# Attention score columns by TensorE during the counting, the first weights split there, and one exponential a tile in attention

**Profiler page.** The page is one execution under the profiler, slowest core; times in us unless marked ns, Lnnn a source line. Parts: engine busy times, 40 slices in busy tenths (PEclk is TensorE's granted clock), DMA queues, the critical chain, the costliest instruction groups (busy, mean ns, idle before and its releaser), DMA issues. The chain is left out here.

```text
span 1828.3 us, 25387 instructions
## 1 busy us (share of the span) xinstructions
PE 1389.7 (76%) x7380; PEld 1212.9 (66%) x7381; DVE 1212.2 (66%) x2319; ACT 617.3 (34%) x962; POOL 294.9 (16%) x328
## 2 busy tenths in 40 slices
PE   2777896609695994999999998499995516687875
PEld 1234662308595894999998998399995315577775
DVE  7897877455999985687887887333222579454452
ACT  2011110221121125678888886332220300142331
POOL 2001111024536000000000000300000220244443
PEclk9557995569897996999999999699997655798998
DMA  5000000554232329552122111761103221245442
GB/s 143 11 18 22 22 25 28 137 155 123 78 122 66 97 77 209 139 156 70 49 76 69 49 49 28 211 176 53 51 26 86 84 72 51 75 150 191 163 148 71
DMA packets 79843, 165.78 MB, mean 91 GB/s; under 512 B 15936, under 2 KB 44860, under 8 KB 78268
## 3 DMA queue, kind: packets, MB, share of 16 engines
q1 hardware_dynamic: 55112, 109.19, 20.7%
q10 hardware_dynamic: 18656, 32.59, 6.4%
q0 software_dynamic: 6000, 23.05, 3.8%
HBM read 121.25 MB, written 49.99 MB: 94 GB/s over the span
## 5 line engine op out<-in xcount | busy, mean ns | idle before, releaser
L1083 PE MATMUL at_acc<-at_h,at_q 125*125 (+1 forms) x2400 | 403.8, 331 | 52.6 <-DVE at_q L1031 30.4
L1083 PEld LDWEIGHTS at_acc<-at_h,at_q 125*125 125x125 f32 x2400 | 397.1, 190 | 59.3 <-issue 44.2
L800 DVE CUSTOM_DVE_ANT_0 pj_junk<-pj_as_bc,far 125x1250 bf16<-125x1250 f32 x120 | 220.3, 1898 | 19.3 <-DMA pj_as_bc<-as_dram 19.3
L1027 DVE TENSOR_TENSOR at_e<-at_e 125x1250 f32<-125x1250 f32 x120 | 174.7, 1455 | 75.2 <-ACT at_e L972 69.0
L1031 DVE SCALAR_TENSOR_TENSOR at_q<-at_e,at_cntt 125x1250 f32<-125x1250 f32 x120 | 175.4, 1461 | 15.6 <-PE at_acc L1083 3.4
L971 ACT ACTIVATE at_e<-at_d_bc,src_score 125x1250 f32<-125x1250 f32 x120 | 162.1, 1351 | 54.7 <-DVE at_q L1031 46.2
L339 PE MATMUL ps_c<-b1h,a1h 125*128 x476 | 140.7, 377 | 36.5 <-DVE b1h L489 23.2
L972 ACT ACTIVATE at_e<-at_d_bc,src_score 125x1250 f32<-125x1250 f32 x120 | 160.2, 1335 | 0.0
L339 PEld LDWEIGHTS ps_c<-b1h,a1h 125*128 x476 | 47.6, 104 | 127.4 <-issue 118.6
L489 DVE TENSOR_SCALAR b1h<-cols,col_t 125x313 f16 x476 | 117.0, 308 | 0.0
L1135 POOL TENSOR_TENSOR mx_w_lo<-mx_w,mx_w_hi 128x768 fp32r<-128x768 f32 x9 | 17.8, 1986 | 591.0 <-ACT mx_w_hi L1184 591.0
(11 more groups left out here) (293 smaller groups left out, 2479.5 us busy)
## 6 DMA issues: line engine op xcount, KB each, us to landing
ex_w<-in_w_dram SPq DMA_DIRECT2D x16, 1152.0 KB, 6.6
at_d_bc<-dd_dram SPq DMA_DIRECT2D x12, 1093.8 KB
h_dram<-pj_ht ACTq DMA_DIRECT2D x30, 337.8 KB
agg_dram<-at_agg SPq DMA_DIRECT2D x12, 840.0 KB
mx_a_in<-agg_dram ACTq DMA_DIRECT2D x30, 336.0 KB
pj_w<-in_W_dram SPq DMA_DIRECT2D x18, 384.0 KB, 5.0
mx_w<-in_W_out_dram SPq DMA_DIRECT2D x18, 384.0 KB, 3.9
at_h<-h_dram ACTq DMA_DIRECT2D x2, 3377.5 KB
```

Source lines behind the costliest of these rows:

```text
L800: dve.tensor_tensor_reduce(out=junk[:, j % 2, :], in0=as_bc[:, h % 2, :], in1=far[:, j, :], scale=1.0, scalar=-3e38, op0=ALU.add, op1=ALU.max,
L1027: dve.tensor_tensor(e[:, i % EB, 0, :], e[:, i % EB, 0, :], e[:, i % EB, 1, :], ALU.max).then_inc(greater, 1)
L1083: last = pe.matmul(acc[:, b, o * CH:(o + 1) * CH], q[:, i % QB, j * P:(j + 1) * P], hs, start=(i == 0 and o == 0), stop=(i == NT - 1), ski ...
```

**Timings so far.**

| what | before |
|---|---|
| median of three runs | 1828.81 us |
| the profiled execution's own time | 1830.03 us |
| its span | 1828.3 us |
| TensorE busy | 1389.7 us (76%), 7380 matmuls |
| VectorE busy | 1212.2 us (66%) |
| ScalarE busy | 617.3 us (34%) |
| GpSimd busy | 294.9 us (16%) |
| granted TensorE clock, mean | 0.845 |

**Reference program.**

```python
# N = 1250 nodes, 40000 edges and N self loops, D = 768, H = 4 heads of C = 192, L = 3 layers
x1 = relu(layernorm(x) @ W_ah + b_ah)
for W, a_s, a_d, b in layers:                       # all three read the same x1
    h = (x1 @ W).reshape(N, H, C)
    as_n, ad_n = (h * a_s).sum(-1), (h * a_d).sum(-1)
    e = leaky_relu(as_n[src] + ad_n[dst], 0.2)
    p = exp(e - segment_max(e, dst)[dst])
    alpha = p / (segment_sum(p, dst)[dst] + 1e-16)
    xs.append(relu(segment_sum(alpha[:, :, None] * h[src], dst).reshape(N, H * C) + b))
x = x + relu(concatenate(xs, 1) @ W_out + b_out)
x = x + expert_mlp(layernorm(x))                    # 8 experts, gate by top_k of the scores
```

**Modification.** During the layer norm's ten buckets TensorE transposes the 18 chunks (128 rows) of the three layers' W, ScalarE evicts them, and TensorE multiplies them by a table that holds the attention vectors head by head; the sums are the score columns of all layers. In the last buckets TensorE computes the scores of all layers at once, and ScalarE and VectorE split the first layer's W. The projection no longer computes columns or scores, GpSimd no longer works there, and VectorE makes the low parts of the later layers' W. The first two broadcasts of scores are loaded by the transposition stage. In attention VectorE forms the larger exponent first (the source score times 0.8 added to one row, then the larger of that and the other), ScalarE takes one exponential in place, and the sums rotate over eight PSUM banks instead of five. Loops over registers there and in the projection are written out.

```diff
+                def turn_chunk(m):
+                    slot, count = ring_slot(KD + m)
+                    pe.wait_ge(w_in[slot], count)
+                    if m:
+                        sum_chunk(m - 1)
+                    else:
+                        pe.wait_ge(a_placed, 1)
+                    for c in range(KD):
+                        last = pe.transpose(acc[:, c // 4, c % 4 * 128:(c % 4 + 1) * 128], w[:, slot, c * 128:(c + 1) * 128], ident[:, :])
+                    last.then_inc(w_turned, 1)
+                def sum_chunk(m):
+                    pe.wait_ge(wt_made, m + 1)
+                    heads = a_heads.rearrange("p (s l) f -> p s l f", s=2)[:, :, m // KD, :]
+                    for c in range(KD):
+                        last = pe.matmul(wa_sums[:, m * 2 * H:(m + 1) * 2 * H], wt[:, m % 2, c, :], heads[:, :, c * H:(c + 1) * H],
+                                         start=(c == 0), stop=(c == KD - 1), skip_group_check=True)
+                    last.then_inc(wa_summed, 1)
+                def seek_scores(nb):
+                    pe.wait_ge(x1_lo_made, NBLK * KD + 2)
+                    for c in range(KD):
+                        for x_part, a_part in ((x1_hi, wa_hi), (x1_hi, wa_lo), (x1_lo, wa_hi)):
+                            last = pe.matmul(score_rows(nb), a_part[:, c, :, :].rearrange("p l s -> p (l s)"),
+                                             x_part[:, c, nb * BLK:(nb + 1) * BLK], start=(c == 0 and x_part is x1_hi and a_part is wa_hi),
+                                             stop=(c == KD - 1 and x_part is x1_lo))
+                    last.then_inc(rows_full, 1)
...
+                for b2 in range(LN_PAIRS):
                     spans = load_spans(pe, b2)
                     for k in range(2):
+                        if b2:
+                            turn_chunk(4 * b2 - 2 + k)
                         ln["turn_tile"](pe, b2, k, ident)
                     for k in range(2):
                         bucket(b2, k, spans[k])
+                        turn_chunk(4 * b2 + k)
+                sum_chunk(CHUNKS - 1)
+                pe.wait_ge(wa_made, 1)
                 pe.wait_ge(padded, 2)
                 pe.wait_ge(w_lo_made, KD)
...
+                for b2 in range(REST, NB // 2):
                     spans = load_spans(pe, b2)
                     for k in range(2):
                         bucket(b2, k, spans[k])
+                        after = 2 * (b2 - REST) + k
+                        if after < NBLK:
+                            seek_scores(after)
+                        elif after == NBLK:
+                            turn_scores()
...
+                def evict_chunk(m):
+                    act.wait_ge(w_turned, m + 1)
+                    if m >= 2:
+                        act.wait_ge(wa_summed, m - 1)
+                    act.activation(wt[:, m % 2, 0:4, :].rearrange("p c k -> p (c k)"), acc[:, 0, :], ACT.Copy)
+                    act.activation(wt[:, m % 2, 4:KD, :].rearrange("p c k -> p (c k)"), acc[:, 1, 0:256], ACT.Copy).then_inc(wt_made, 1)
+                def split_first(c):
+                    slot, count = ring_slot(KD + CHUNKS + c)
+                    act.wait_ge(w_in[slot], count)
+                    act.wait_ge(acc_full, NBLK * KD)
+                    act.activation(w_hi[:, c, :], w[:, slot, :], ACT.Copy).then_inc(w0_hi_made, 1)
...
                     for k in range(2):
                         copy_bucket(b2, k)
+                        after = 2 * (b2 - REST) + k
+                        if after < KD:
+                            split_first(after)
+                        if after == NBLK - 1:
+                            copy_rows()
...
+                def lower_first(c):
+                    slot, _ = ring_slot(KD + CHUNKS + c)
+                    dve.wait_ge(w0_hi_made, c + 1)
+                    dve.tensor_tensor(w_lo[:, c, :], w[:, slot, :], f32(w_hi[:, c, :]), ALU.subtract).then_inc(w0_lo_made, 1)
+                def keep_scores():
+                    dve.wait_ge(scores_turned, 1)
+                    turned = score_cols.rearrange("p (t l s) -> p l t s", t=NT, l=L)
+                    dve.tensor_scalar(src_score2[:, :, :, :], turned[:, :, :, 0:H], NEG_SLOPE, None, ALU.mult)
+                    dve.tensor_scalar(src_score[:, :, :, :], turned[:, :, :, 0:H], 1.0 - NEG_SLOPE, None, ALU.mult)
+                    dve.tensor_copy(dst_score[:, :, :, :], turned[:, :, :, H:2 * H])
+                for b2 in range(REST, NB // 2):
                     spans = load_spans(dve, b2)
                     for k in range(2):
                         mark(b2, k, spans[k])
-        return x1_hi, x1_lo
-def turn_counts(nc, sem, ident, cnt_dram, far, cntt_dram):
+                        after = 2 * (b2 - REST) + k
+                        if after < KD:
+                            lower_first(after)
+                        elif after == KD:
+                            keep_scores()
+        return x1_hi, x1_lo, w_hi, w_lo
...
+                for h in range(2):
+                    for r0, r1 in PARTS:
+                        sp.dma_start(as_bc[r0:r1, h, :], as_dram[h:h + 1, :].broadcast_to([r1 - r0, N])).then_inc(as_in[h], 16)
...
                 pool.memset(ht[:, :, :, C:CH], 1.0).then_inc(ones_made, 1)
-                for l in range(L):
-                    for c in range(KD):
-                        n = l * KD + c
-                        pool.wait_ge(w_in[n % RING], 16 * (n // RING + 1))
-                        if l:
-                            pool.wait_ge(a_in, 32 * (l + 1))
-                            pool.wait_ge(prod_used, n)
-                            pool.tensor_tensor(prod[:, :, :], w[:, n % RING:n % RING + 1, :].broadcast_to([128, 2, D]),
-                                               a_bc[:, :, :], ALU.mult).then_inc(prod_made, 1)
-                        pool.wait_ge(w_hi_made, n + 1)
-                        pool.tensor_tensor(w_lo[:, l % 2, c, :], w[:, n % RING, :], f32(w_hi[:, l % 2, c, :]),
-                                           ALU.subtract).then_inc(w_lo_made, 1)
             @block.scalar
...
-                def sum_first(c):
...
-                def sum_columns(l, c):
-                    dve.wait_ge(prod_made, (l - 1) * KD + c + 1)
-                    dve.tensor_reduce(wa[:, c, :], prod[:, :, :].rearrange("p a (h c) -> p (a h) c", h=H),
-                                      AX_X, ALU.add).then_inc(prod_used, 1)
...
+                def lower(n):
+                    l, c = n // KD + 1, n % KD
+                    dve.wait_ge(w_hi_made, n + 1)
+                    dve.tensor_tensor(w_lo[l % 2][:, c, :], w[:, n % RING, :], f32(w_hi[l % 2][:, c, :]), ALU.subtract
+                                      ).then_inc(w_lo_made, 1)
...
-                            c, late = divmod(h * NT + j + 1, EVERY)
-                            if l + 1 < L and not late and c <= KD:
-                                if c == 1:
-                                    dve.wait_ge(wa_made, l + 1)
-                                sum_columns(l + 1, c - 1)
-                                if c == KD:
-                                    split_columns(l + 1)
-                        if h == 0:
-                            keep_scores(l)
+                            c, late = divmod(h * NT + j - LOWER_FROM, LOWER_EVERY)
+                            if l + 1 < L and not late and 0 <= c < KD:
+                                lower(l * KD + c)
                     ad = dst_score[:, l, :, :]
...
-                dve.wait_ge(a_in, 32)
-                for c in range(KD):
-                    sum_first(c)
-                split_columns(0)
                 for l in range(L):
                     greatest(l)
...
-                                last = pe.transpose(st[:, i * 2 * H:(i + 1) * 2 * H], rows[:, i * P:(i + 1) * P],
-                                                    ident[0:2 * H, 0:2 * H])
-                            last.then_inc(scores_turned, 1)
-                        if more and t == AHEAD:
-                            seek_scores(l + 1)
-                        if not more and t in DD_AT:
-                            turn_dd(DD_AT.index(t))
-                seek_scores(0)
-                with pe.Fori(0, L - 1) as l:
-                    multiply(l, True)
-                multiply(L - 1, False)
+                        multiply(l, t)
+                        if (l, t) in DD_AT:
+                            turn_dd(DD_AT.index((l, t)))
                 turn_dd(L - 1)
...
     QB = 5
-    EB = 2
+    EB = 4
+    AFORE = 2
+    LEAD = 3
+    TILES = HEADS * NT
+    BANKS = NT // 2
+    ROUND = 8
     PIECES = ((0, 1), (1, 4), (4, NT))
...
-        e = sb("at_e", [P, EB, 2, N], F32)
+        e = sb("at_e", [P, EB, N], F32)
...
-        acc = ctx.enter_context(nc.psum_tensor("at_acc", [P, NT // 2, 512], F32))
+        acc = ctx.enter_context(nc.psum_tensor("at_acc", [P, ROUND, 512], F32))
...
-                def exps(g, k, i):
```

(138 more changed lines are left out.)

374 lines of the change are left out of this document (168 added, 206 removed).

**Predicted.** The prediction took the projection's TensorE to be starved by VectorE, which GpSimd slows, and counting to pay for the moved work. Projection -100, attention -20 and counting +35 gave -85 us, so 1744 us, range 1708 to 1778.

**Outcome.** The edit saved 2.6% of the run time.

The changed kernel takes 1782.48 us (median of four, 1780.47 to 1784.39) against 1829.39 us for the kernel before on the same chip: the ratio is 0.9742, 95% interval 0.9722 to 0.9761, so 47 us are gained. The prediction was 1744 us with a range of 1708 to 1778.

A forecast was written before the change was run, and what follows sets the result against it.

The forecast's parts named there:

- The projection: Projection stage: TensorE is starved by VectorE; without column sums and GpSimd work, thirty tiles take 189 us; 100 us off.
- Attention: Attention stage, some 430 us: most gaps at a head's start go, VectorE keeps two passes a tile; 20 us off.
- rotating banks, one exponential, more buffers: Attention: these three together remove most of the gaps at a head's start; 20 us off for the stage.
- The counting: Counting stage: eighteen chunks add 50 us of TensorE, 20 showing; the last buckets add 15 us; together 35 us more.
- The last twelve buckets: Counting's last buckets: scores and first weight split add 15 us, as VectorE waits for ScalarE's high part after the bucket's copy.
- The scores' products: Counting's last buckets: the scores, together with the first weight split, add 15 us.
- The sum: Whole kernel: projection -100, attention -20 and counting +35 give -85 us, so 1744 us.

**Why the prediction was right about the projection and wrong about the time.**

The main cause of the measured outcome: the projection and attention give 129 us by the marks of the traces, and the counting takes back 74 us, 53 of them in its first ten buckets by the work on the 18 chunks of W, nearly all of it on TensorE. With the chunks' transposes, evictions and products left out, and their loads and the written-out loops kept, the first ten buckets ended at 146.2 us instead of 200.6 (147.2 before the change).

- **The projection, predicted at 100 us less: right.** The claim was that TensorE starves there for VectorE, and needs 6.3 us for each of thirty tiles. From the last copy of counts to the last copy of h it took 343.2 us before and takes 244.1 us now, 99.1 us less, and the thirty copies of h stand 6.4 us apart (185.6 us over 29). The waits of 28.6 and 30.5 us for score columns are gone. VectorE's maxima took 4.77 us and 1.46 us in the same stage of the kernel before, with GpSimd at work and idle, and take 1457 ns in the mean now that GpSimd has nothing to do (1898 ns over all 120 before). The table of specifications of the Trainium skill, "GPSIMD Engine Reference", section "1. Specifications", says that GpSimd shares its SBUF interfaces with VectorE and contends with VectorE's instructions that have two SBUF inputs; these maxima have two, and the rows agree. No run put GpSimd's work or the column sums alone back, so the stage's two causes are read from traces and not kept apart.
- **Attention, predicted at 20 us less: right in kind, too small.** It is 30.3 us shorter by the marks, and 29.0 with the new stage alone in the old kernel. TensorE is busy 100.00 us of 100 instead of 93.12. The prediction gave three reasons: rotating banks, one exponential, more buffers. The banks were not it: with five instead of eight the kernel took 1775.46 us, where 1779 is the estimate for eight on that chip (1768.34 us with VectorE's low parts later, and the 11.0 us that those gave). What went away is in the traces: VectorE waited 32.0 us for ScalarE's exponentials in 250 us of the kernel before, in seven waits of up to 4.6 us at the heads' ends, where ScalarE also empties the banks; ScalarE was busy 80.5 us of 100 and is now busy 51.0, and the wait is in the list no more. Whether the single exponential does it alone, or the two tiles of lead or the written-out loops have a part in it, was not tried and stays open.
- **The counting, predicted at 35 us more: this step failed, in its price and in its overlap.** The prediction put "eighteen chunks at six transposes and six products, roughly 0.25 us each" at 50 us of TensorE (18 times 12 times 0.25 us is 54) and expected 20 to show, so 30 to be hidden. Each f32 product takes two matmuls, so a chunk has 18 instructions, not 12, and its two halves take 2.55 us (products) and about 1.3 us (transposes) from start to next start at the low clock: about 70 us for eighteen chunks at that clock. And none of it was hidden: up to the tenth bucket TensorE's busy time rose by 54.3 us and the stretch by 53.4. Three chunks stand in one piece between pairs of buckets, 15.6 us long, and VectorE, two granules (of 500 edges) ahead, waited 11.99 us there. With the reduced f32 form the products took 22.1 us less of TensorE and the counting was 22.4 us shorter. With one-hot tiles for four granules the first ten buckets were 21.9 us shorter, with 20.6 us less waiting on VectorE; but of these TensorE's gaps gave only 5.9, and 16.0 were TensorE's busy time on the same instructions, part of them because seven groups of products ran in 1.48 to 1.52 us where one had. So the price is shown; that the piece's place is a cause beside it is likely, and its share stays open.
- **The low clock was nearly half of the products' price where it held.** The twelve products took 2.70 us at a granted clock of 0.50 (1.2 GHz) and 1.48 us at 0.98 (close to the full 2.4 GHz), and their weight loads 2.63 and 1.42 us. The Trainium skill, "TensorE: Matmul & The Clock Gate", section "LDWEIGHTS (loading the stationary operand)", gives a weight load its column count divided by 1.2 in ns. By an estimate from that page twelve loads of 128 columns are 1.28 us; the trace has 1.42 us at nearly full clock, which is near it, and 2.63 us at the low clock, twice as much, and there the measured time holds.
- **The next eighteen buckets, forgotten: 8.1 us.** After the tenth bucket the last chunk is summed and split by ScalarE and VectorE before anything else goes on; VectorE waits 6.76 us there. Without the chunks this was gone (124.6 us against 134.7), and with four granules too (124.5).
- **The last twelve buckets, predicted at 15 us: right.** They take 12.6 us more. The scores' products, named beside it, cost at most 1.6 of them. The main reason was named: VectorE waits for ScalarE's high part of the first weights, which comes only after the bucket's copy. With VectorE's low part one bucket later the twelve took 66.5 us instead of 77.5, against 64.9 before the change.
- **The sum.** Predicted: -100 - 20 + 35 = -85. By the marks: -99.1 - 30.3 + 74.1, and 5.8 us more after attention, where the code is unchanged. The counting is 39 us over its term, and that is the miss. The 5.8 us stay open; they lie in the experts' stage. The stretch after attention took 691.8 to 694.9 us in the changed kernel and in four others with its attention stage, among them 692.8 us where only attention was new, and 688.2 us in the one profile of the kernel before.

**What to carry to other kernels.**

Work moved to an engine that looks idle is not free when another engine is tied to it by a short ring: here 54.3 us of added work made the stretch 53.4 us longer, although TensorE had been idle for a quarter of it. Ask how long a piece the work makes without a break, and how far the partner may run ahead in it; a longer ring gave back 21.9 us here. Count a small f32 product by its weight loads (two each here, 0.21 us apart at the low clock), not by its eight columns. And where one engine's result is needed by a second that both follow a third, hand it over one round later: one moved call gave 11 us here.

**What was not expected of the hardware.**

Twelve products of eight columns with 128-column weights took 2.70 us at clock 0.50 and 1.48 us at 0.98 in the same kernel, so products that are bound by their weight loads slow down with the granted clock too. The clock of a profile is not to be trusted at its start: up to 94 us it was given as 1.00, while the same twelve products took 2.70 us. And one execution of the kernel with five banks took 3443.92 us where four others took 1775.3 to 1776.7. Its profile gives a granted clock of 1.0 throughout, which for the same reason doesn't show that the clock was full. The copies of h stood 16.3 us apart instead of 6.4 (638.2 to 1110.3 us for thirty), and the matmuls of 384 columns in the projection lasted 682 ns in the mean instead of 344, while VectorE's maxima took 1456 ns, as in the changed kernel (1457). What held TensorE isn't known.
